# One decoder layer's cross attention moved into the block of its self attention, as a pipeline of batches, with projections and scores in f32r

**Profile.** One profiled execution on the slowest core, in us unless ns is written; L12 is line 12 of the kernel. 1 busy time (PEld: TensorE's weight loads), 2 busy tenths in 40 slices (PEclk: granted clock), 3 DMA queues, 4 the chain that ended last, 5 costly groups with the idle time before them and its releaser, 6 DMA issues. The chain is left out here.

```text
span 3679.6 us, 59073 instructions
## 1 busy us (share of the span) xinstructions
PE 3274.2 (89%) x22922; PEld 2589.4 (70%) x22933; DVE 1971.0 (54%) x4261; ACT 1638.5 (45%) x3821; POOL 1452.4 (39%) x1183
## 2 busy tenths in 40 slices
PE   6876899999788698599898898989998999989996
PEld 4543588888655355489555676868776888779995
DVE  4643322222466365467555464558776666655554
ACT  3541332332255355255254454335555656535553
POOL 2100144443311177177333443133333433329984
PEclk9988999999899799799899898999999999999998
DMA  1001100000000000054000101011000000026662
GB/s 55 2 2 50 39 18 35 18 18 1 21 2 2 22 1 1 13 200 173 27 2 3 42 6 46 1 36 47 1 1 33 6 5 3 1 75 210 220 198 72
DMA packets 53089, 157.37 MB, mean 43 GB/s; under 512 B 13394, under 2 KB 31586, under 8 KB 40404
## 3 DMA queue, kind: packets, MB, share of 16 engines
q1 hardware_dynamic: 49076, 143.42, 11.2%
q0 software_dynamic: 3744, 10.23, 0.9%
HBM read 142.58 MB, written 10.26 MB: 42 GB/s over the span
## 5 line engine op out<-in xcount | busy, mean ns | idle before, releaser
L1707 POOL TENSOR_TENSOR prob<-prob,inv 128x512 f32<-128x512 f32 x320 | 331.9, 1042 | 556.2 <-DVE inv L1748 551.4
L1632 ACT ACTIVATE prob<-bank,nmax 128x256 f32<-128x256 f32 x640 | 298.0, 475 | 64.7 <-DVE nmax L1742 64.6
L2902 DVE TENSOR_TENSOR product<-bank,silu 128x512 f32<-128x512 f32 x128 | 88.6, 692 | 388.1 <-PE bank L2728 332.8
L2857 POOL TENSOR_TENSOR hL<-product,hH 128x512 fp32r<-128x512 f32 x128 | 166.0, 1297 | 320.9 <-ACT hH L2804 320.9
L1742 DVE TENSOR_REDUCE nmax<-bank 128x2 f32<-128x512 f32 x320 | 219.3, 686 | 91.2 <-PE bank L1611 86.5
L2796 ACT ACTIVATE silu<-bank 128x512 f32<-128x512 f32 x128 | 76.5, 598 | 367.5 <-PE bank L2728 367.4
L2294 DVE TENSOR_REDUCE nmax<-bank 128x2 f32<-128x512 f32 x256 | 164.4, 684 | 116.5 <-PE bank L2008 116.4
L2728 PE MATMUL bank<-xH,upH 128*128 128x512 f32 x512 | 201.9, 394 | 5.8 <-POOL upL L2844 5.8
L2728 PE MATMUL bank<-xL,upH 128*128 128x512 f32 x512 | 201.3, 393 | 0.0
L2728 PE MATMUL bank<-xH,upL 128*128 128x512 f32 x512 | 199.7, 390 | 0.0
L1568 PE MATMUL bank<-ident,prob 128*128 128x128 f32 x1280 | 168.7, 274 | 7.4 <-POOL prob L1707 7.3
(11 more groups left out here) (507 smaller groups left out, 10567.5 us busy)
## 6 DMA issues: line engine op xcount, KB each, us to landing
W<-in_L_ffn_experts SPq DMA_DIRECT2D x80, 1024.0 KB, 5.7
W<-in_L_ffn_experts SPq DMA_DIRECT2D x8, 1536.0 KB, 7.8
slots_y<-W SPq DMA_DIRECT2D x23, 256.0 KB, 6.3
W<-strips SPq DMA_DIRECT2D x4, 768.0 KB, 7.2
cs<-in_ctxT SPq DMA_DIRECT2D x20, 128.0 KB, 2.4
W<-in_L_ffn_experts SPq DMA_DIRECT2D x9, 256.0 KB, 4.4
X<-in_x SPq DMA_DIRECT2D x1, 2048.0 KB, 8.3
W<-in_L_ffn_experts SPq DMA_DIRECT2D x1, 2048.0 KB, 7.4
```

The source lines that it names most:

```text
L1632: ins = nc.scalar.activation(m_.prob[p % 2][:, e * 512 + j * S:e * 512 + (j + 1) * S], bank(key)[:, j * S:(j + 1) * S], ACT.Exp, bias=m_.n ...
L1707: nc.gpsimd.tensor_tensor(pr, pr, m_.inv[:, slot(p, e):slot(p, e) + 2].unsqueeze(2).to_broadcast([P, 2, S]), ALU.mult)\
L2857: nc.gpsimd.tensor_tensor(m_.hL[:, at], m_.product[s % 2][:, :], m_.hH[:, at].bitcast(F32), ALU.subtract).then_inc(g.h_low.sem, 1)
```

**Starting point.**

| what | us |
| --- | --- |
| median of 3 runs | 3655.78 (3647.58 to 3657.95) |
| the profiled execution, its own time | 3681.37 |
| its span, first to last instruction | 3679.6 |
| TensorE busy in the span | 3274.2 (89%) |
| VectorE / ScalarE / GpSimd busy | 1971.0 / 1638.5 / 1452.4 |
| mean granted TensorE clock | 0.946 |

**Computes.**

```python
x = _layernorm(x + _L0_attn_ref(x, ...), axis=-1)
x = _layernorm(x + _L0_xattn_ref(x, ctx_768, ...), axis=-1)
x = _layernorm(x + _L0_ffn_ref(x, ...), axis=-1)
```

**Change tried.** The self attention's block takes the cross attention in as a guest; the separate block, `small_loads` and `attention` are deleted. The guest is a pipeline over single batches, four steps of the host's loop for each. Batch b starts at step 61 + 4b (`start_of`); the loop gets ten more steps (99 in place of 89). Each engine calls `one_head(s)` at the end of step s, after the host's work of that step. PE's phases, in steps after the start: 0 transposes of x and V of the first half of the keys; 1 K; 2 Q; 3 scores and V of the second half; 5 transposes of the probabilities; 6 product with V. VectorE ends the batch in phase 8. Within a step the older batch's phases (6, 5, 3) come first. Projections and scores are taken as three f32r products each; the transposes and the product with V stay f32. The context's rows 192 to 255 are padded with zeros.

In step 49 VectorE scales Q's weights and bias, ScalarE copies all 128 x 1536 guest weights to f32r and GpSimd takes the low part. From step 73 on the small products of both pipelines rotate over banks 6, 7, 0, 1 in place of 6 and 7. SyncE loads the guest's biases and the first two batches' context right after the prefetch of the guest's weights at the block's start, later batches' at step 52 + 4b once the buffer has been split, and prefetches the feed-forward weights when the last output projection (step 87) is in its bank. The host's V buffers move into unused columns of the two weight buffers, and guest tiles take the stack tiles that the host has finished with.

The first two pieces are the common set-up and bank order, the next two SyncE's, the rest TensorE's and the driver's:

```diff
+    if one:
+        o_ = One(nc, g, scope, ow, olay, m_.stack)
+        STEPS = 8 * (NB - 1) + V_AT + 23
+    def start_of(b):
+        return 8 * (NB - 1) + V_AT + 13 - 4 * (NB - 1 - b)
+    def batch_at(s, phase):
+        if not one:
+            return None
+        b, r = divmod(s - phase - start_of(0), 4)
+        return b if r == 0 and 0 <= b < NB else None
...
+        if s == S_AT + 8 * NB:
+            banks = (6, 7, 0, 1)
+        for phase, key in ((6, "o"), (5, "p"), (3, "s"), (0, "x"), (0, "v0"), (3, "v1"), (1, "k"), (2, "q")):
+            b = batch_at(s, phase)
+            if b is not None:
+                misc((key, b))
...
+            for s in range(STEPS):
+                b = batch_at(s, -9)
+                if b is not None and b >= 2:
+                    sp.wait_ge(g.cs_low.sem, g.cs_low.base + b - 1)
+                    ctx_load(sp, b)
...
+            if one:
+                filled(sp, ("Y", NB - 1))
+                prefetch(nc, g, sp, n + 2)
...
+            def one_head(s):
+                b = batch_at(s, 6)
+                if b is not None:
+                    freed(pe, ("p", b)), freed(pe, ("v0", b)), freed(pe, ("v1", b))
+                    to = claim(("o", b))
...
+                b = batch_at(s, 5)
+                if b is not None:
+                    freed(pe, ("s", b))
+                    to = claim(("p", b))
...
+                b = batch_at(s, 3)
+                if b is not None:
+                    freed(pe, ("q", b)), freed(pe, ("k", b))
+                    to = claim(("s", b))
+                    for qt in range(2):
+                        for m in range(2):
+                            for at, (q_, k_) in enumerate(((o_.qH, o_.kH), (o_.qL, o_.kH), (o_.qH, o_.kL))):
...
+                b = batch_at(s, 0)
+                if b is not None:
+                    pe.wait_ge(g.x_final.sem, g.x_final.base + b + 1)
+                    to = claim(("x", b))
...
+                    pe.wait_ge(g.cs_low.sem, g.cs_low.base + b + 1)
+                    values(b, 0)
+                b = batch_at(s, 3)
+                if b is not None:
+                    values(b, 1)
+                b = batch_at(s, 1)
+                if b is not None:
+                    projected(("k", b), "k", o_.csH[b % 2], o_.csL[b % 2])
+                b = batch_at(s, 2)
+                if b is not None:
+                    freed(pe, ("x", b))
+                    projected(("q", b), "q", o_.xTH, o_.xTL)
...
-                    g.attention_memory(scope)
-                    small_loads(nc, g, name)
-                    attention(nc, g, name, n)
+                    assert name == "L0_xattn"
```

More of the change, by code:

```diff
@@ L1849, in __init__ @@
         self.kT = [sb(f"kT{b}", 8 * S, F32R) for b in range(3)]
-        self.V = [sb(f"V{b}", 2 * 16 * VW) for b in range(4)]
+        self.V = V or [sb(f"V{b}", 2 * 16 * VW) for b in range(4)]
         self.probT = [sb(f"probT{b}", 512) for b in range(4)]
@@ L1875, in attention16 @@
     STEPS = 8 * (NB - 1) + V_AT + 13
+    one = guest is not None
+    o_, ow, olay = None, g.W[(n + 1) % 2], layout(guest) if one else None
+    if one:
[8 more added lines that the diff above has]
+        return b if r == 0 and 0 <= b < NB else None
     ident = g.ident
@@ L1985, in done, with three, projected @@
                 ins.then_inc(g.filled[u.bank(key)].sem, 1)
+            def three(part, k, c0, c1, hi, lo):
+                at = olay[part][0] + k * D
+                w_h, w_l = o_.wH[:, at + c0:at + c1], o_.wL[:, at + c0:at + c1]
+                return ((w_h, hi), (w_h, lo), (w_l, hi))
+            def projected(key, part, hi, lo):
+                to = claim(key)
+                for m in range(2):
+                    for k in range(2):
+                        passes = three(part, k, m * P, (m + 1) * P, hi[:, k * S:(k + 1) * S], lo[:, k * S:(k + 1) * S])
+                        for at, (w_, x_) in enumerate(passes):
+                            mm = nc.tensor.matmul(to[:, m * S:(m + 1) * S], w_, x_, start=(k == 0 and at == 0), stop=(k == 1 and at == 2))
+                done(key, mm)
@@ L2133, in _, with columns @@
                                 done(("ST", b, h), mm)
+                one_head(s)
         @block.scalar
         def _(act):
+            def columns(key, b, out, c0, sig):
+                filled(act, (key, b))
+                for m in range(2):
+                    ins = nc.scalar.activation(out[:, m * S:(m + 1) * S], bank((key, b))[:, m * S:(m + 1) * S], ACT.Identity,
+                                               bias=o_.cols[:, c0 + m:c0 + m + 1])
+                ins.then_inc(sig.sem, 1)
@@ L2362, in attention16 @@
     g.rstd_ready.base += NB
+    if one:
+        for sig in (g.ctx_padded, g.q_scaled, g.w_high, g.w_split):
+            sig.base += 1
+        for sig in (g.x_final, g.x_high, g.cs_high, g.cs_low, g.q_high, g.k_high, g.in_var, g.in_rstd):
+            sig.base += NB
+        g.inv_ready.base += 2 * NB
+        for half in g.ctx_half:
+            half.base += 32 * NB // 2
 def wait_weights(eng, g, n):
```

880 lines of the change are left out of this document (188 added, 692 removed).

**After the run.** Run time went down by 1.7%.

The changed kernel takes 3592.7 us in the median of four runs (3586.3 to 3596.9), the kernel before beside it 3654.9 (3647.6 to 3658.0): ratio 0.9829, 95% interval 0.9818 to 0.9841, so some 62 us less. The forecast was 3592 in a range of 3565 to 3618, faster. The profiled execution took 3586.3 us, its span 3584.6, at a mean clock of 0.957.

A forecast was written before the change was run, and what follows sets the result against it. PE's work (110.5 us) plus exposed waits (25.7) bound the stage: 136.2 + 2 (step 49) + 8 (clock) = 146.2 us in place of 210.2, 64 less; 3655.8 - 64 = 3592 us, range 3565 to 3618.

The forecast's parts named there:

- the overlap: From step 61's scores to the feed-forward's first transpose, guest and host together: 146.2 us in place of 210.2.
- The walk through the queues: Step durations followed through the in-order engine queues from step 61 to the last norm: 136.2 us, 25.7 of it waits.
- the 8 us for the clock: PE's 110.5 us of work in the stage at a mean clock of 0.93: 8 us more, bounds 0 and 30.
- 110.5 / 0.93: PE's guest and host work from step 61 on, 110.5 us, divided by the assumed mean clock of 0.93.
- Step 49: Preparing the guest's weights in a busy self-attention step costs 2 us, bounds 0 and 6.
- The context off the path at 0: GpSimd's low part of the context, 1.29 us a guest batch, lies off the path and costs 0.
- the upper bound of 5.6: VectorE's norm meeting GpSimd's context subtraction in all eight guest batches: 8 x 0.7 = 5.6 us.
- The price of a meeting at the port: VectorE's norm pair beside a GpSimd operation takes 0.7 us longer per meeting; taken as 0 in the sum.
- Denser: Rival, chance 0.17: banks and VectorE stall PE less, waits 13 us, no clock loss; 87 us saved, 3569 us.
- slower by the clock: Rival, chance 0.03: short waits keep PE at 1.2 GHz through the stage; 231.3 us, 21 lost, 3677 us.
- no change: Rival, chance 0.03: the stage's mean clock is near 0.55, so the kernel's time stays the same.
- No overlap: Rival, chance 0.14: the guest fills no holes and follows in its own rhythm; stage 180.7 us, 29.5 saved, 3626 us.

The follow-up runs named there:

- the context in time: The changed kernel with the guest context's rounding and low part for batches 1 to 7 one step earlier; 3588.1 us, ratio 0.9811.
- the split moved: The kernel with the earlier context, its split of the guest's weights moved from step 49 to step 52; 3587.3 us, ratio 0.9815.
- all f32: The changed kernel with the guest's projections and scores as single f32 products, nothing split; 3576.8 us, ratio 0.9775.
- scores f32: Earlier context and weights' split at step 52, plus guest scores as single f32 products, projections still f32r; 3572.8 us, ratio 0.9773.
- split in pieces: The scores f32 kernel with the weights' split cut into three pieces of 512 columns in steps 52 to 54; 3576.4 us, ratio 0.9785.
- no overlap: The changed kernel with the guest's first batch starting only after the host's last step; 3646.9 us, ratio 0.9978.

**Why the prediction was right.**

**Right, by its main step: the overlap.** 50 of the 57 us of the stage go when the overlap goes, some 40 if the context's extra waits there are left out. The walk through the queues was close. From transpose to transpose: the first three batches 57.4 us (walked 56.7), the next three 45.5 (45.8; its own terms, 40.6 + 3 x 1.1 + 1.5, give 45.4), the seventh 16.8 (14.7), the last with the end 24.1 (19.0). The walked figures hold nothing of the 8 us for the clock, which fell mostly in the last two. Before the scores TensorE waits 0.5 us in each of the first three batches, then 1.0, 1.0 and 1.4, then 2.6 and 1.8; 0.7, 1.1 and 2 were walked. TensorE was busy 121.4 us where 110.5 / 0.93 = 118.8 was taken; what was not busy 26.7 against 25.7 of waits. The mean clock of the stage comes to 0.95 from the eight stretches, 0.93 was taken.

**Step 49 was sized too small.** "I take 2, as the lags leave a step of slack": it cost 4.4 to 5.2 us (A 31.5 to 32.2 against 27.1). The slack was not enough: VectorE's low part met GpSimd's subtraction at the port, and ScalarE's rounding stood before copies that TensorE waits for. The range of 0 to 6 held it.

**The context off the path at 0 was wrong.** "In my walk the norm's end comes before that subtraction, so 0": the port was weighed, the queue was not. ScalarE rounds the context behind the exponentials of the batch before, so in the late, short cycles GpSimd is late and TensorE waits 6.2 us; moved, B fell by 8, more than the upper bound of 5.6, which stood for another mechanism. The prediction had named TensorE waiting for the context as a sign of being wrong, and this one did show.

**The price of a meeting at the port**, 0.7 us, was too low for long operations: 3.15 us in step 49 (3.82 less 0.67), 1.0 us in the row of L255. The exclusive lock that the Trainium skill ("SBUF — State Buffer", section "SBUF: two separate sides") states is the better rule here: in both cases VectorE's operation ends just behind GpSimd's.

**Both misses lie inside C**: step 49 took 4.6 us for 2, and from step 61 on it took 148.1 us for 144.2. That is 6.5 of the 6.8 us by which the stage gave less than foreseen (57.2 for 64). The median came out within a microsecond because the times show 5 us more than the stage, and the kernel before ran 1 us faster beside it; that closeness is luck.

**The rivals.** Denser, slower by the clock, no change: not seen. *No overlap* was priced 22 us too well (29.5 saved, measured 7): a lone batch takes 13.6 us and not 10.7. The 16.1 us of waits for the context were priced at nothing, and TensorE is busy 87.7 us where 69.6 and the clock's 8 were taken. The walk had put the clock's loss as one sum over the stage; the mean clock is 0.95 with the overlap and 0.83 without it, where TensorE waits in every turn.

**Not weighed: what f32r costs.** The prediction took the f32r products at 0.12 us each, which the traces confirm (308.04, 308.16, 308.28 us and on), and the low parts as short waits; it had no case with fewer splits. From the change (mean B 144.1) to everything f32 (130.7): the context in time -8.4, the split moved -1.1, no low parts of K and Q -6.8, projections in f32 +2.9; with step 49's 4.5 this is the 18 us of C. The 1.1 us is no more than what B varies by. Of the fastest three, all f32, scores f32 and split in pieces (0.9775, 0.9773, 0.9785), none can be told from the others; each beats the change by 16 to 20 us.

**What to carry to other kernels.**

A pipeline hung into the emptying of another is worth what the emptying leaves idle, and a walk through the in-order queues gave it here to 4 us in 148, though the same walk was 22 us off for the case without overlap. Most of what it missed is work booked as off the path that stands behind something else in its queue. Before splitting operands for a faster product, count the engines' hand-overs that the split adds: where TensorE waits for the operands anyway, as before the scores here, a longer single product cost nothing and kept its clock up. Moving a product later to cover one wait delays whoever takes its result, and all that stands behind it in that engine's queue: here VectorE, with the host's work.

**What was not expected of the hardware.**

- A VectorE operation of two numbers a partition took 1.17 us instead of 0.17 beside GpSimd's 1.27 us subtraction, in four traces: even the shortest can wait for the other's end.
- With pauses of 1.6 and 1.8 us in each turn of 13.6 us (no overlap), TensorE's rows stand at the lower level of the clock in a part of each turn (granted clock 0.71 to 0.89 by turn); with pauses of at most 1.0 us (all f32) the granted clock stayed at 1.00 up to the last batch, where it was 0.98.
- The stage repeats to 1 us between executions while the 3230 us behind it vary by 10, and once by 30: a part of a kernel can be compared in single profiles far more finely than its whole time.
